# A LayerNorm's small steps moved from VectorE to GpSimd, and a weight scan's loads moved from SyncE's queue to GpSimd's

## Chip, cores and metric

The program runs on all 8 cores of one Trainium2 chip. The cores exchange nothing: each takes half of one of four sequences (2048 of 4096 tokens) and writes its own part of the output. The metric is the device time in microseconds of the slowest core.

## Reference

```python
xn = _layernorm(x, axis=-1)      # (x - mean) / sqrt(var + 1e-5), x: (4, 4096, 1024)
x = x + _L0_attn_ref(xn, ...) + _L0_ffn_ref(xn, w_gate, w_up, w_down)

def _weight_quant(w):
    scale = 1.0 / jnp.clip(jnp.mean(jnp.abs(w)), 1e-05)
    return jnp.clip(jnp.round(w * scale), -1.0, 1.0) / scale
def _act_quant(x):
    scale = 127.0 / jnp.clip(jnp.max(jnp.abs(x), axis=-1, keepdims=True), 1e-05)
    return jnp.clip(jnp.round(x * scale), -128.0, 127.0) / scale
```

The attention has a local part (a window of 128 tokens, 16 heads) and a part over 64 pooled chunks of the sequence. The feed-forward part has gate, up and down projections of 1024 by 4096 whose weights are quantized to three values and whose activations to 8 bits. Two things matter for the change: the mean of the absolute values of each of the three weights, which takes a scan of all 12.6 million numbers, and the LayerNorm with the activation's quantization.

## The kernel before

The kernel is written engine by engine. Each phase is a list of functions, one per engine, in which the programmer writes the order of the instructions and every semaphore wait. Counters cV, cS, cT and cG count finished instructions of VectorE (DVE), ScalarE (ACT), TensorE (PE) and GpSimd (POOL). The pairs dS, dG and dW count landed DMAs. `ck(label)` notes the counters at a place in the program, and `w(e, label, counter)` makes engine e wait until the counter has come to what was noted. Between phases every engine waits for everything (`full_barrier`). An engine takes its instructions strictly in the written order, so an instruction that waits holds up all behind it on that engine.

Two early phases are touched.

**pabs, the weight scan** (lines 336 to 404). Forty-eight slices of 1 MB (16 of each of gate, up and down) are loaded into two buffers `absb`. SyncE issues the loads (line 353). ScalarE sums the absolute values of each slice (line 367). The load of slice idx waits for ScalarE's work on slice idx - 2, since it takes the same buffer. Slices of gate and up are 128 x 8 pieces of 256 numbers (1 KB). Slices of down are 128 x 2 pieces of 1024 numbers (4 KB). Nothing else runs in this phase until a short sum at its end.

**pa, LayerNorm and quantization** (lines 425 to 588). Thirty-three tiles of 128 tokens by 1024 go through in order: one halo tile, 16 own tiles, 16 of the other half of the sequence (needed for pooling only). For each tile j:

- SyncE loads it into one of two buffers (line 430), once the tile two before has been normalized.
- DVE sums the rows (line 440), ACT sums the squares (line 529).
- DVE makes mean, variance (lines 443 to 451); ACT takes the square root (line 535); DVE takes the reciprocal (455), refines it by one Newton step (458 to 467), and makes the offset (470). All of these are 128 x 1 numbers, one per token, and each needs the one before it. `e.drain()` stands between them.
- DVE normalizes: for an own tile into `xnf` (478), then a copy to bf16 (482), the row maximum (484), three small steps (487 to 492), the quantized copy once ACT has rounded (500), and two copies of the transposed tile out of PSUM (514, 516). For another tile it is one instruction (506).
- PE transposes and pools. POOL stores the quantized own tile (line 580), and has nothing else to do in this phase.

DVE's line 440 for tile j + 1 stands behind all of tile j's work on DVE.

Of the kernel before, what the change touches and what calls it, by code (L numbers as in the profile page):

```python
# [14 lines left out]
D = 1024  # L15
# [13 lines left out]
EPS = 1e-5  # L29
# [35 lines left out]
def build_nc():  # L65
# [273 lines left out]
    def pabs_sync(e, ck, w):  # L339
# [4 lines left out]
        for mat in range(3):  # L344
            for sl in range(16):
# [7 lines left out]
                dSp[idx % 2].tag(e.dma_start(  # L353
# [5 lines left out]
    def pabs_scalar(e, ck, w):  # L359
        for idx in range(48):  # L360
# [29 lines left out]
    def pabs_tensor(e, ck, w):  # L390
# [10 lines left out]
        (blk.sync, pabs_pre), (blk.sync, pabs_sync),  # L401
# [31 lines left out]
    def pa_vec(e, ck, w):  # L433
        base = CK.get(("pa", "d0"))
        last_own = None
        for j, (kind, i) in enumerate(tiles):
            if base is not None and not isinstance(e, _StubEng):
                c = dSp[j % 2]
                e.wait_ge(c.h, base[c.name] + 16 * (j // 2 + 1))
            e.reduce_sum(stt[:, 0:1], xbuf[:, j % 2, :], axis=AX.X)  # L440
            w(e, "s_sq_%d" % j, cS)
            e.drain()
            e.tensor_scalar(out=mv[:, :], in0=stt[:, 0:1], scalar1=1.0 / D,
                            scalar2=None, op0=Alu.mult)
            e.tensor_scalar(out=t1[:, :], in0=stt[:, 1:2], scalar1=1.0 / D,
                            scalar2=EPS, op0=Alu.mult, op1=Alu.add)
            e.drain()
            e.tensor_scalar(out=t2[:, :], in0=mv[:, :], scalar1=mv[:, :],
                            scalar2=None, op0=Alu.mult)
            e.drain()  # L450
            cV.tag(e.tensor_tensor(out=t1[:, :], in0=t1[:, :], in1=t2[:, :],
                                   op=Alu.subtract))
            ck("v_var_%d" % j)
            w(e, "s_sqrt_%d" % j, cS)
            cV.tag(e.reciprocal(out=r0[:, :], in_=s_t[:, 0:1]))
            ck("v_r0_%d" % j)
# [12 lines left out]
            e.drain()
            e.tensor_scalar(out=t4[:, :], in0=mv[:, :], scalar1=rr[:, :],  # L470
                            scalar2=-1.0, op0=Alu.mult, op1=Alu.mult)
            e.drain()
            if j >= 2:
                w(e, "t_done_%d" % (j - 2), cT)
            if kind == "own":
                if last_own is not None:
                    w(e, "s_rnd_%d" % last_own, cS)
                e.tensor_scalar(out=xnf[:, :], in0=xbuf[:, j % 2, :],
                                scalar1=rr[:, :], scalar2=t4[:, :],
                                op0=Alu.mult, op1=Alu.add)  # L480
                e.drain()
                cV.tag(e.tensor_copy(xnb[:, j % 2, :], xnf[:, :]))  # L482
                ck("v_xnb_%d" % j)
                e.reduce_max(am[:, :], xnf[:, :], axis=AX.X,
                             apply_absolute_value=True)
                e.drain()
                e.tensor_scalar(out=am[:, :], in0=am[:, :], scalar1=1e-5,
                                scalar2=None, op0=Alu.max)
                e.drain()
                e.reciprocal(out=t3[:, :], in_=am[:, :])  # L490
                e.drain()
# [3 lines left out]
                e.drain()  # L495
                e.reciprocal(out=sxr[:, i:i + 1], in_=s_t[:, 1:2])
# [23 lines left out]
    def pa_scalar(e, ck, w):  # L520
        base = CK.get(("pa", "d0"))
        last_own = None
        for j, (kind, i) in enumerate(tiles):
# [3 lines left out]
            if j >= 1:  # L527
                w(e, "v_var_%d" % (j - 1), cV)
# [4 lines left out]
            if j >= 1:  # L533
                w(e, "v_r0_%d" % (j - 1), cV)
# [1232 lines left out]
```

## Time and profile before

| What | us |
|---|---|
| median of 3 runs | 2720.76 (2719.3 to 2792.86) |
| the profiled execution | 2730.17 |
| its span on the slowest core, core 2 | 2728.6 (other cores 2696.5 to 2725.2) |

The rows further down are of this one execution on core 2. Times in them are microseconds from the start of the span, durations microseconds or, where marked, nanoseconds. The span leaves out 1.6 us of the execution's time. The phases by time: loads of constants to 17, the weight scan to 240, LayerNorm to 512, projections and attention to 1530, gate and up to 2040, quantization of the down weight to 2180, down projection to the end.

### The profile page before, as it was taken

How to read it: one execution, taken by the hardware profiler on the slowest of the kernel's cores; microseconds unless marked ns; L12 is line 12 of the kernel's file. 1: busy time of each engine (PE TensorE's matmuls, PEld its weight loads, DVE VectorE, ACT ScalarE, POOL GpSimd, SP SyncE). 2: the span in 40 equal slices, each digit the busy share in tenths (PEclk: the TensorE clock that was granted, in tenths of full speed). 3: DMA queues.
4: the chain of work that ended last, by engine and by line, in shares of the span. 5: the costliest groups of instructions: out<-in, count | busy, mean ns of one | idle time of the engine just before them, and what ended most of it. 6: DMA issues, size and time to landing. Idle time of an engine off the chain costs nothing.

```text
span 2728.6 us, 24452 instructions; the slowest of 8 cores (2696.5 to 2728.6 us)
## 1 busy us (share of the span) xinstructions
PE 1356.9 (50%) x6982; PEld 682.8 (25%) x6982; DVE 1240.2 (45%) x2629; ACT 644.2 (24%) x1403; POOL 87.4 (3%) x109
## 2 busy tenths in 40 slices
PE   0000111279923333333557389999960355555555
PEld 0000000034812222222103234444420122222222
DVE  0002777434566666776662433433325343344433
ACT  2443222100043333333220033333224101111110
POOL 0000000001000000000001000101000000000000
PEclk9999999989955555555658589999985677667777
DMA  7884222323200000000004544444235422333320
GB/s 180 225 242 163 77 72 91 65 28 37 30 1 1 1 1 1 1 1 1 8 1 126 157 164 139 170 153 156 78 104 190 134 91 98 108 108 108 108 98 26
DMA packets 116865, 241.60 MB, mean 89 GB/s; under 512 B 26496, under 2 KB 64512, under 8 KB 114688
## 3 DMA queue, kind: packets, MB, share of 16 engines
q1 hardware_dynamic: 76912, 175.03, 20.7%
q0 software_dynamic: 39824, 65.02, 8.5%
q8 instruction: 61, 1.00, 0.2%
q14 instruction: 68, 0.56, 0.1%
HBM read 195.99 MB, written 54.53 MB: 92 GB/s over the span
## 4 chain that ended last, share of the span: by engine, by line
PE 46%; DVE 19%; DMA 13%; issue 12%; ACT 7%; DVEq 2%; SPq 0%; ACTq 0%; POOL 0%; POOLq 0%
PE pb L1447 8%; PE pb L1453 8%; PE pb L1625 5%; PE pb L1627 5%; PE pb L1077 3%; DVE am L1543 3%; DMA wdf<-wdT 2%; DMA absb<-wgT 2%; ACT tq_sb L1598 2%; PE pb L812 2%; PE pb L792 2%; PE pb L1061 2%; PE pb L775 2%; DMA absb<-wuT 2%; PE pb L1092 2%
## 5 line engine op out<-in xcount | busy, mean ns | idle before, releaser
L1447 PE MATMUL pb<-wgq,XQ 128*128 128x512 bf16 x1024 | 389.7, 381 | 31.6 <-DVE wuq L1401 31.6
L1453 PE MATMUL pb<-wuq,XQ 128*128 128x512 bf16 x1024 | 389.6, 380 | 0.0
L1614 PE MATMUL pb<-identb,xh_tm 128*128 128x128 bf16 x512 | 61.6, 305 | 346.5 <-DVE xh_tm L1561 346.3
L1625 PE MATMUL pb<-wdq,xh_fm 128*128 128x512 bf16 x512 | 214.3, 419 | 30.9 <-DVE xh_fm L1568 30.9
L1430 DVE SCALAR_TENSOR_TENSOR hwb<-pb,usc,sg_sb 128x512 f32<-128x512 f32 x128 | 96.1, 751 | 288.9 <-ACT sg_sb L1348 288.9
L1077 PE MATMUL pb<-identb,pe_sb 128*128 128x128 bf16 x512 | 74.8, 300 | 286.6 <-DVE pe_sb L1011 286.6
L1627 PE MATMUL pb<-wdq,xh_fm 128*128 128x512 bf16 x512 | 213.8, 418 | 0.0
L1598 ACT ACTIVATE tq_sb<-hrb,sh_t 128x4096 f32<-128x4096 f32 x16 | 59.3, 3707 | 493.3 <-DVE dsc_t L1554 493.3
L1348 ACT ACTIVATE sg_sb<-pb,gsc 128x512 f32<-128x512 f32 x128 | 87.8, 686 | 313.6 <-PE pb L1447 308.3
L1017 DVE CAST pt_sb<-pb 128x512 bf16<-128x512 f32 x128 | 88.5, 691 | 120.6 <-PE pb L1077 120.6
L1614 PEld LDWEIGHTS pb<-identb,xh_tm 128*128 128x128 bf16 x512 | 49.5, 138 | 362.7 <-issue 361.6
L1447 PEld LDWEIGHTS pb<-wgq,XQ 128*128 128x128 bf16 x1024 | 100.5, 98 | 153.6 <-issue 33.7
L1576 DVE SCALAR_TENSOR_TENSOR obuf<-pb,dsc_t,atl 128x512 f32<-128x512 f32 x16 | 12.0, 751 | 263.5 <-PE pb L1627 263.5
L1029 ACT ACTIVATE pe_sb<-pb,smax 128x256 bf16<-128x256 f32 x128 | 60.6, 473 | 298.8 <-DVE smax L998 293.7
L1453 PEld LDWEIGHTS pb<-wuq,XQ 128*128 128x128 bf16 x1024 | 100.5, 98 | 121.6 <-issue 1.7
L1077 PEld LDWEIGHTS pb<-identb,pe_sb 128*128 128x128 bf16 x512 | 44.4, 127 | 343.9 <-issue 343.9
L392 PE MATMUL pb<-stt,onesf 128*1 128x3 f32 x2 | 0.2, 165 | 239.8 <-DVE stt L375 239.8
L367 ACT ACTIVATE absd<-absb 128x2048 f32<-128x2048 f32 x48 | 91.6, 1909 | 114.2 <-DMA absb<-wgT 42.2
L984 DVE SCALAR_TENSOR_TENSOR pb<-pb,lmask_t 128x512 f32<-128x512 f32 x128 | 89.5, 699 | 28.4 <-PE pb L1061 28.4
L373 DVE TENSOR_REDUCE stt<-absS 128x1 f32<-128x16 f32 x1 | 0.2, 170 | 222.4 <-ACT absd L367 222.4
L556 PE MATMUL pb<-identb,xnb 128*128 128x128 bf16 x136 | 17.2, 306 | 155.7 <-DVE xnb L482 144.1
L1061 PE MATMUL pb<-k_fm,qz 128*128 128x256 bf16 x256 | 80.3, 417 | 19.5 <-DVE qz L979 15.8
(197 smaller groups left out, 2465.2 us busy)
## 6 DMA issues: line engine op xcount, KB each, us to landing
h_scr<-hwb POOLq DMA_DIRECT2D x32, 1024.0 KB, 5.8
hrb<-h_scr SPq DMA_DIRECT2D x16, 2048.0 KB, 11.2
absb<-wgT SPq DMA_DIRECT2D x16, 1024.0 KB, 7.3
absb<-wuT SPq DMA_DIRECT2D x16, 1024.0 KB, 7.2
absb<-wdT SPq DMA_DIRECT2D x16, 1024.0 KB, 5.8
wq<-wgT SPq DMA_DIRECT2D x8, 2048.0 KB, 9.9
wq<-wuT SPq DMA_DIRECT2D x8, 2048.0 KB, 12.2
wdf<-wdT SPq DMA_DIRECT2D x32, 512.0 KB, 4.3
```

The lines of the kernel that those rows point to most:

```text
L367: cS.tag(e.activation(out=absd[:, idx % 2, :], in_=absb[:, idx % 2, :], func=AFT.Abs, accum_out=absS[:, idx:idx + 1]))
L984: nstt = cV.tag(e.scalar_tensor_tensor(out=pb[bs][:, :], in0=pb[bs][:, :], scalar=0.125, in1=mk, op0=Alu.mult, op1=Alu.add))
L1017: cV.tag(e.tensor_copy(pt_sb[:, p, :], pb[3 * (p2 % 2) + 1][:, :]))
L1061: inst = e.matmul(pb[bs][:, 256 * sub:256 * sub + 256], qz[:, sub, 128 * qt:128 * qt + 128], k_fm[:, c, 128 * qt:128 * qt + 256], start=Tr ...
L1077: inst = e.matmul(pb[3 * (p2 % 2) + 1][:, 128 * q4:128 * q4 + 128], pe_sb[:, p2 % 4, 128 * q4:128 * q4 + 128], identb[:, :], start=True, s ...
L1430: cV.tag(e.scalar_tensor_tensor(out=hwb[:, g4 % 2, it % 4, :], in0=pb[2 + tt % 2][:, :], scalar=usc[:, tt:tt + 1], in1=sg_sb[:, :], op0=Al ...
L1447: inst = e.matmul(bg[:, :], XQ[:, kk, 128 * tt:128 * tt + 128], wgq[:, nt % 2, kk, :], start=(kk == 0), stop=(kk == 7))
L1453: inst = e.matmul(bu[:, :], XQ[:, kk, 128 * tt:128 * tt + 128], wuq[:, nt % 2, kk, :], start=(kk == 0), stop=(kk == 7))
L1598: cS.tag(e.activation(out=tq_sb[:, :], in_=hrb[:, tt % 2, :], func=AFT.Copy, scale=sh_t[:, tt % 2:tt % 2 + 1], bias=C_RND))
L1614: inst = e.matmul(bnk[:, 128 * u:128 * u + 128], xh_tm[:, 128 * kc:128 * kc + 128], identb[:, :], start=True, stop=True)
L1625: e.matmul(bd0[:, :], xh_fm[:, kk, :], wdq2[:, kk, 0:512], start=(kk == 0), stop=(kk == 31))
L1627: inst = e.matmul(bd1[:, :], xh_fm[:, kk, :], wdq2[:, kk, 512:1024], start=(kk == 0), stop=(kk == 31))
```

## The change

Four edits:

1. In pabs the 48 loads are issued by POOL in place of SyncE (`dWp` counts them). Their waits and shapes are the same.
2. In pa the small LayerNorm steps go from DVE to POOL: mean, variance, the Newton step and the offset, nine instructions of 128 x 1 per tile. POOL waits for its own counter between those that depend on each other. DVE keeps the row sum and one reciprocal.
3. The reciprocal now comes ahead of the square root: DVE takes 1/(var + eps) into `stt[:, 5:6]`, ACT takes its root into `r0`.
4. In the own tiles `e.drain()` gives way to a wait of DVE for its own counter, and the last reciprocal (`sxr`) becomes a product of the row maximum and 1/127.

```diff
-                dSp[idx % 2].tag(e.dma_start(
+                dWp[idx % 2].tag(e.dma_start(
...
-        (blk.sync, pabs_pre), (blk.sync, pabs_sync),
+        (blk.gpsimd, pabs_pre), (blk.gpsimd, pabs_sync),
...
-            e.reduce_sum(stt[:, 0:1], xbuf[:, j % 2, :], axis=AX.X)
-            w(e, "s_sq_%d" % j, cS)
-            e.drain()
...
-            w(e, "s_sqrt_%d" % j, cS)
-            cV.tag(e.reciprocal(out=r0[:, :], in_=s_t[:, 0:1]))
...
+            cV.tag(e.reduce_sum(stt[:, 0:1], xbuf[:, j % 2, :], axis=AX.X))
+            ck("v_rsum_%d" % j)
+            w(e, "g_var_%d" % j, cG)
+            cV.tag(e.reciprocal(out=stt[:, 5:6], in_=t1[:, :]))
+            ck("v_rc_%d" % j)
+            w(e, "g_ln_%d" % j, cG)
...
-                e.drain()
+                e.wait_ge(cV.h, nxn)
...
-                e.reciprocal(out=sxr[:, i:i + 1], in_=s_t[:, 1:2])
+                n3 = cV.tag(e.tensor_scalar(out=sxr[:, i:i + 1], in0=am[:, :],
+                                            scalar1=1.0 / 127.0, scalar2=None,
+                                            op0=Alu.mult))
...
-            w(e, "v_var_%d" % j, cV)
+            w(e, "v_rc_%d" % j, cV)
             if j >= 1:
-                w(e, "v_r0_%d" % (j - 1), cV)
-            cS.tag(e.activation(out=s_t[:, 0:1], in_=t1[:, :], func=AFT.Sqrt))
+                w(e, "g_ln_%d" % (j - 1), cG)
+            cS.tag(e.activation(out=r0[:, :], in_=stt[:, 5:6], func=AFT.Sqrt))
...
     def pa_gp(e, ck, w):
         for j, (kind, i) in enumerate(tiles):
+            w(e, "v_rsum_%d" % j, cV)
+            w(e, "s_sq_%d" % j, cS)
+            e.tensor_scalar(out=mv[:, :], in0=stt[:, 0:1], scalar1=1.0 / D,
+                            scalar2=None, op0=Alu.mult)
+            n1 = cG.tag(e.tensor_scalar(out=t1[:, :], in0=stt[:, 1:2],
+                                        scalar1=1.0 / D, scalar2=EPS,
+                                        op0=Alu.mult, op1=Alu.add))
+            e.wait_ge(cG.h, n1)
+            n2 = cG.tag(e.tensor_scalar(out=t2[:, :], in0=mv[:, :],
+                                        scalar1=mv[:, :], scalar2=None,
+                                        op0=Alu.mult))
+            e.wait_ge(cG.h, n2)
+            n3 = cG.tag(e.tensor_tensor(out=t1[:, :], in0=t1[:, :], in1=t2[:, :],
+                                        op=Alu.subtract))
+            ck("g_var_%d" % j)
+            w(e, "s_sqrt_%d" % j, cS)
...
+            cG.tag(e.tensor_scalar(out=t4[:, :], in0=mv[:, :], scalar1=rr[:, :],
+                                   scalar2=-1.0, op0=Alu.mult, op1=Alu.mult))
+            ck("g_ln_%d" % j)
             if kind == "own":
                 w(e, "v_xq_%d" % j, cV)
```

What stands in a row on DVE in pa, for an own tile from its row sum to its normalization, before (`stt` holds the sums, `mv` the mean, `r_72` the reciprocal root, `t_67` to `t_70` are scratch; what an instruction waits for stands in brackets):

```order
L440 TENSOR_REDUCE stt<-xbuf 128x1 [waits dSb]
L443 TENSOR_SCALAR mv<-stt 128x1 [waits cS]
L445 TENSOR_SCALAR t_67<-stt 128x1
L448 TENSOR_SCALAR t_68<-mv 128x1
L451 TENSOR_TENSOR t_67<-t_67,t_68 128x1
L455 RECIPROCAL r_72<-s_t 128x1 [waits cS]
L458 TENSOR_SCALAR t_69<-r_72 128x1
L461 TENSOR_SCALAR t_69<-t_69,t_67 128x1
L464 TENSOR_SCALAR t_69<-t_69 128x1
L467 TENSOR_SCALAR rr<-r_72,t_69 128x1
L470 TENSOR_SCALAR t_70<-mv,rr 128x1
L478 TENSOR_SCALAR xnf<-xbuf,rr,t_70 128x1024
```

The same place on DVE after the change, one tile later in the program so that all of its waits stand there, up to the quantized copy:

```order
L440 TENSOR_REDUCE stt<-xbuf 128x1 [waits dSa]
L443 RECIPROCAL stt<-t_67 128x1 [waits cG]
L451 TENSOR_SCALAR xnf<-xbuf,rr,t_70 128x1024 [waits cG,cT,cS]
L455 CAST xnb<-xnf 128x1024 [waits cV]
L457 TENSOR_REDUCE am<-xnf 128x1
L460 TENSOR_SCALAR am<-am 128x1 [waits cV]
L464 RECIPROCAL t_69<-am 128x1 [waits cV]
L466 TENSOR_SCALAR s_t<-t_69 128x1 [waits cV]
L469 TENSOR_SCALAR sxr<-am 128x1
L475 TENSOR_SCALAR xqb<-qtmp 128x1024 [waits cS]
```

Nine instructions have left DVE between the row sum and the normalization, and DVE waits for POOL's counter twice there. On POOL the tile is now this row, where before only the store stood:

```order
L555 TENSOR_SCALAR mv<-stt 128x1 [waits cV,cS]
L557 TENSOR_SCALAR t_67<-stt 128x1
L561 TENSOR_SCALAR t_68<-mv 128x1 [waits cG]
L565 TENSOR_TENSOR t_67<-t_67,t_68 128x1 [waits cG]
L569 TENSOR_SCALAR t_69<-r_72 128x1 [waits cS]
L573 TENSOR_SCALAR t_69<-t_69,t_67 128x1 [waits cG]
L577 TENSOR_SCALAR t_69<-t_69 128x1 [waits cG]
L580 TENSOR_SCALAR rr<-r_72,t_69 128x1 [waits cG]
L584 TENSOR_SCALAR t_70<-mv,rr 128x1 [waits cG]
L589 DMA xq_scr<-xqb 128x1024 [waits cV]
```

Seven of these ten begin with a wait for POOL's own counter or for ACT's root, and the store of tile j stands between tile j's steps and those of tile j + 1. In the weight scan the loads stand on POOL, ahead of its first LayerNorm step:

```order
L353 DMA absb<-wgT 128x8x256 x2
L353 DMA absb<-wgT 128x8x256 [waits cS] x14
L353 DMA absb<-wuT 128x8x256 [waits cS] x16
L353 DMA absb<-wdT 128x2x1024 [waits cS] x16
L256 UNCONDITIONAL_BRANCH
```

The same four rows of loads have left SyncE's queue; each load waits for the same counter as before.

## Rows read from the trace of the kernel before

**Rows 1.** The page, part 1: busy time by engine.

```profile
PE 1356.9 (50%) x6982; PEld 682.8 (25%) x6982; DVE 1240.2 (45%) x2629; ACT 644.2 (24%) x1403; POOL 87.4 (3%) x109
```

**Rows 2.** Busy time by stretch: scan of gate, of down; own tiles.

```profile
core 2: us, PE busy (x) PEld busy (x) DVE busy (x) ACT busy (x) POOL busy (x), PEclk, DMA share, GB/s
17.00:103.00 86.00, 0.00 (x0) 0.00 (x0) 0.00 (x0) 33.00 (x32) 0.00 (x0) 1.00 0.77 206
...
176.00:238.00 62.00, 0.00 (x0) 0.00 (x0) 0.00 (x0) 31.32 (x33) 0.00 (x0) 1.00 0.81 265
...
257.00:434.00 177.00, 29.83 (x160) 15.80 (x160) 129.73 (x342) 39.54 (x67) 8.79 (x16) 1.00 0.21 72
```

**Rows 3.** Weight scan: one buffer's turn, in order of time (start, us, what).

```profile
63.12 1.91 ACT L367 ACTIVATE absd<-absb 128x2048 f32<-128x2048 f32 x1 [1.69 <-DMA absb<-wgT]
64.93 0.19 ACT L367 ACTIVATION_READ_ACCUMULATOR absd<-absb 128x1 f32 x1
65.19 22.71 SPq L353 DMA_DIRECT2D absb<-wgT  x6
...
71.62 1.91 ACT L367 ACTIVATE absd<-absb 128x2048 f32<-128x2048 f32 x1 [1.72 <-DMA absb<-wgT]
...
DMA to landing us min/median/max: 4.9/6.8/13.2
```

**Rows 4.** Own tile, in order of time: start, us, engine, line.

```profile
320.73 1.21 DVE L440 TENSOR_REDUCE stt<-xbuf 128x1 f32<-128x1024 f32 x1
...
322.30 0.21 DVE L448 TENSOR_SCALAR t<-mv 128x1 f32<-128x1 f32 x1
322.59 0.16 DVE L451 TENSOR_TENSOR t<-t,t 128x1 f32<-128x1 f32 x1
322.90 0.20 ACT L535 ACTIVATE s_t<-t 128x1 f32<-128x1 f32 x1 [3.11 <-DVE t L451]
323.20 0.16 DVE L455 RECIPROCAL r<-s_t 128x1 f32<-128x1 f32 x1 [0.45 <-ACT s_t L535]
...
325.00 0.81 DVE L478 TENSOR_SCALAR xnf<-xbuf,rr,t 128x1024 f32<-128x1024 f32 x1 [0.21 <-issue]
...
327.78 0.15 DVE L487 TENSOR_SCALAR am<-am 128x1 f32<-128x1 f32 x1
328.00 0.16 DVE L490 RECIPROCAL t<-am 128x1 f32<-128x1 f32 x1
```

**Rows 5.** Other tile, in order of time.

```profile
450.58 1.21 DVE L440 TENSOR_REDUCE stt<-xbuf 128x1 f32<-128x1024 f32 x1
...
454.78 0.81 DVE L506 TENSOR_SCALAR xnb<-xbuf,rr,t 128x1024 bf16<-128x1024 f32 x1
...
455.51 1.21 DVE L440 TENSOR_REDUCE stt<-xbuf 128x1 f32<-128x1024 f32 x1
```

**Rows 6.** POOL and DVE: the same MEMSET, and POOL's start behind DVE.

```profile
0.53 0.10 POOL L66 MEMSET const-float32-1.0<- 128x1 f32 x1
...
16.76 0.06 DVE L326 MEMSET onesf<- 128x1 f32 x1
...
318.92 0.69 DVE L500 TENSOR_SCALAR xqb<-qtmp 128x1024 bf16<-128x1024 f32 x1 [1.22 <-ACT qtmp L541]
...
320.15 0.54 POOL L580 DMA_DIRECT2D xq_scr<-xqb  x1 [10.41 <-DVE xqb L500]
```

**Rows 7.** Down projection: DVE steps that wait for DVE's own semaphore.

```profile
2214.71 0.15 DVE L1546 TENSOR_SCALAR t<-am 128x1 f32<-128x1 f32 x1
2214.97 0.16 DVE L1549 RECIPROCAL t<-t 128x1 f32<-128x1 f32 x1
```

**Rows 8.** DMA issues: KB each, median us from issue to landing.

```profile
h_scr<-hwb POOLq DMA_DIRECT2D x32, 1024.0 KB, 5.8
...
xbuf<-x_own SPq DMA_DIRECT2D x16, 512.0 KB, 3.3
...
attn_scr<-attn_buf POOLq DMA_DIRECT2D x16, 512.0 KB, 3.0
```

More of the change, by code:

```diff
@@ L477, in pa_vec @@
                     w(e, "s_rnd_%d" % last_own, cS)
[L478 to L481, printed above, removed]
+                nxn = cV.tag(e.tensor_scalar(out=xnf[:, :], in0=xbuf[:, j % 2, :],
+                                             scalar1=rr[:, :], scalar2=t4[:, :],
+                                             op0=Alu.mult, op1=Alu.add))
+                e.wait_ge(cV.h, nxn)
                 cV.tag(e.tensor_copy(xnb[:, j % 2, :], xnf[:, :]))
                 ck("v_xnb_%d" % j)
[L484 to L491, printed above, removed]
+                nam = cV.tag(e.reduce_max(am[:, :], xnf[:, :], axis=AX.X,
+                                          apply_absolute_value=True))
+                e.wait_ge(cV.h, nam)
+                n1 = cV.tag(e.tensor_scalar(out=am[:, :], in0=am[:, :],
+                                            scalar1=1e-5, scalar2=None,
+                                            op0=Alu.max))
+                e.wait_ge(cV.h, n1)
+                n2 = cV.tag(e.reciprocal(out=t3[:, :], in_=am[:, :]))
+                e.wait_ge(cV.h, n2)
                 cV.tag(e.tensor_scalar(out=s_t[:, 1:2], in0=t3[:, :],
@@ L527, in pa_scalar @@
             if j >= 1:
-                w(e, "v_var_%d" % (j - 1), cV)
+                w(e, "g_var_%d" % (j - 1), cG)
             cS.tag(e.activation(out=sqd[:, j % 2, :], in_=xbuf[:, j % 2, :],
@@ L577, in pa_gp @@
         for j, (kind, i) in enumerate(tiles):
+            w(e, "v_rsum_%d" % j, cV)
[4 more added lines that the diff above has]
+                                        scalar1=1.0 / D, scalar2=EPS,
+                                        op0=Alu.mult, op1=Alu.add))
+            e.wait_ge(cG.h, n1)
[7 more added lines that the diff above has]
+            w(e, "s_sqrt_%d" % j, cS)
+            n5 = cG.tag(e.tensor_scalar(out=t3[:, :], in0=r0[:, :],
+                                        scalar1=r0[:, :], scalar2=None,
+                                        op0=Alu.mult))
+            e.wait_ge(cG.h, n5)
+            n6 = cG.tag(e.tensor_scalar(out=t3[:, :], in0=t3[:, :],
+                                        scalar1=t1[:, :], scalar2=None,
+                                        op0=Alu.mult))
+            e.wait_ge(cG.h, n6)
+            n7 = cG.tag(e.tensor_scalar(out=t3[:, :], in0=t3[:, :], scalar1=-0.5,
+                                        scalar2=1.5, op0=Alu.mult, op1=Alu.add))
+            e.wait_ge(cG.h, n7)
+            n8 = cG.tag(e.tensor_scalar(out=rr[:, :], in0=r0[:, :],
+                                        scalar1=t3[:, :], scalar2=None,
+                                        op0=Alu.mult))
+            e.wait_ge(cG.h, n8)
+            cG.tag(e.tensor_scalar(out=t4[:, :], in0=mv[:, :], scalar1=rr[:, :],
+                                   scalar2=-1.0, op0=Alu.mult, op1=Alu.mult))
+            ck("g_ln_%d" % j)
             if kind == "own":
```

30 lines of the change are left out of this document (1 added, 29 removed).

## The prediction

> **What bounds the kernel now.** I read the page first, then the busy time by stretch, then the two touched phases in order of time, then POOL's own rows. The page shows no single bound: PE is busy for half of the span and POOL for 3% [rows 1]. So each phase has to be read for itself, and only two are touched. The barrier after each phase lets no gain or loss of one be taken up by the next.
>
> In the weight scan, from 17 to about 238 us, only ACT computes, some 33 us of the first 86, and the 16 DMA engines are busy for 0.77 to 0.81 of the time at 206 GB/s (1 KB pieces) and 265 GB/s (4 KB pieces) [rows 2]. One turn of a buffer: ACT starts at 63.12 and ends at 65.12, SyncE issues the next load into that buffer at 65.19, and ACT starts on it at 71.62 [rows 3]. The turn is 8.5 us here, of which 2.0 are ACT and 6.4 the load; over the phase it is 221 us / 24 = 9.2 us, since each buffer turns 24 times. Two loads are in flight, and landing takes 6.8 us at the median [rows 3]. So the bound is a loop of load latency, shared DMA time and ACT, and any delay between ACT's end and the first byte may lengthen it.
>
> In the tile phase DVE is busy for 129.7 of 177 us in the own tiles [rows 2], and there is hardly a gap on it that isn't a wait within the chain. From the end of the row sum (320.73 + 1.21 = 321.94) to the normalization at 325.00 an own tile spends 3.06 us on 128 x 1 steps [rows 4]. Another tile spends 454.78 - 451.79 = 2.99 us, of a period of 455.51 - 450.58 = 4.93 us [rows 5]. Everything there hangs in one line: the next row sum stands behind the normalization on DVE, so what this stretch loses or gains counts 33 times in full.
>
> **The change part by part.** Taking nine instructions off DVE doesn't shorten the line by itself. Each tile still needs them one after the other, DVE has nothing else in its queue that could run meanwhile, and DVE now stands waiting behind POOL where it worked before. What decides is whether a step on POOL, with its wait, is shorter than one on DVE.
>
> The steps on DVE take 0.15 us where both factors are numbers in the instruction, 0.21 where one is read from memory, 0.16 for the subtraction [rows 4, 7]. Eight steps of POOL lie in line: one of 0.15, one of 0.21, the subtraction, then four of 0.21 and one of 0.15 for root, Newton and offset. That is 1.51 us at DVE's durations. The ninth (mean) runs ahead of the first; I allow 0.07 for issuing it.
>
> How long POOL takes for them no row shows. From below: a MEMSET of 128 x 1 takes POOL 0.10 us, and DVE 0.06 [rows 6]. The steps read and compute, so they can't well be shorter than 0.10. I take the ratio of these two rows, 1.67, as the nearest thing to a price of the same kind of work: 1.51 x 1.67 = 2.52 us. Of the waits: a DVE step that waits for DVE's own counter starts 2214.97 - 2214.86 = 0.11 us behind the end of the other [rows 7]; I take 0.11 for each of the eight waits in front of a POOL step, 0.88 us. POOL to DVE happens twice, at the 0.10 that ACT to DVE takes; DVE's reciprocal is 0.16, DVE to ACT 0.15, ACT's root 0.20 [rows 4].
>
> Sum: 0.07 + 2.52 + 0.88 + 0.20 + 0.16 + 0.15 + 0.20 = 4.18 us, against 3.06 and 2.99. That is +1.12 for 16 own tiles and +1.19 for 17 others: 17.9 + 20.2 = **+38 us**.
>
> The bounds: with every step at MEMSET's 0.10 the sum is 0.80 + 1.66 = 2.46 us, a gain of 0.60 and 0.53 a tile, -19 us. From above: POOL starts its store at 320.15, 0.54 us behind the end of DVE's line 500 at 319.61 [rows 6], where DVE or ACT start within 0.15. If each of eight POOL steps started that late, the sum would be 4.18 + 8 x 0.43 = 7.62 us, +152 us. I stay near the low end because a store has addresses to work out before it shows and a small step hasn't.
>
> The Trainium skill, in "GPSIMD Engine Reference", section "Engine selection", puts two-input elementwise work on GpSimd at about half of VectorE's speed and one-input work near par. No row here shows either for 128 x 1. By a factor of two on all eight, which is an estimate from that page, the sum would be 16 us higher.
>
> Moving the reciprocal ahead of the root changes no count: DVE, ACT, then on, as before, only with POOL on both sides. Its cost is in the sum. The store of the quantized tile stands on POOL between two tiles. It starts at 320.15 and takes 0.54 [rows 6]; DVE's next row sum ends at 321.94 [rows 4], so POOL is free 1.25 us before it is wanted. If that cover went, each own tile would lose the rest of the store.
>
> Own counter in place of the drain, in the own tiles: from line 487 to line 490 it is 0.22 us with a drain [rows 4], from line 1546 to 1549 0.26 with a semaphore [rows 7], so 0.03 to 0.04 more for each of four waits: 0.12 x 16 = **+2 us**. The bound from below is nothing. The new form of `sxr` is hidden: DVE waits 1.22 us for ACT's rounding right behind it [rows 6]. The loads of the tiles get more time than before, not less.
>
> The weight scan: SyncE issues 0.07 us behind ACT's end [rows 3], POOL starts 0.54 us behind its releaser [rows 6]. That is 0.47 us more in each turn, 24 x 0.47 = 11 us if none of it is hidden. Some is, since two loads share the engines and a load that starts later meets less of the other. I take **+10 us**. From below nothing, since the DMA engines are busy for four fifths anyway. From above: 0.5 MB issued by POOL land in 3.0 us and 1 MB in 5.8 [rows 8], 187 GB/s for the second half; at that rate the 50.3 MB of the scan take 269 us in place of 221, +48 us. Those two are writes to HBM; SyncE's 0.5 MB read takes 3.3 [rows 8], no less than POOL's write, and so I stay near the latency term.
>
> The Trainium skill says in "DMA: Bandwidth & Descriptors", section "Issuing engines are not separate DMA queues", that all issuing engines feed the same 16 DMA engines and that the issuer saves only its own time. By that the scan would change by nothing, and the whole sum would be +40 us, 2761.
>
> Total: 38 + 2 + 10 = +50 us. The profiled execution took 2730.2 us, of which the span is 2728.6; with 50 more it would be 2780. It lies 9.4 us above the median of the runs shown, 2720.8, and I put the same 50 on that: **2771 us**, 1.8% more. A measurement of this kernel can tell about 2%, 54 us, from no change.
>
> **The rivals.**
>
> *POOL's steps are as cheap as its MEMSET (not slower).* Place: between row sum and normalization. It decides below an average of 0.285 us for step and wait together, where 0.78 + 8 x 0.285 comes to the 3.06 of now. For it: the only small POOL work in the trace is that short. Against: it neither reads nor waits. With steps of 0.10, -19 + 2, and a scan that hides its delay: 2704 us. Chance 0.15.
>
> *POOL is slow to start.* If the delay of 0.54 us stands at only the two entries from other engines, that is 2 x 0.43 x 33 = 28 us more, +78 in all, 2799 us; at all eight waits it would be 2771 + 114 = 2885. For it: the delay is in the trace, at a store for which POOL had long been idle. Against: that row is a DMA issue. Chance 0.20.
>
> *POOL takes twice DVE's time for each step.* The eight steps come to 2 x 1.51 = 3.02 us, 0.50 more a tile than in my sum, and with the rest unchanged to 2771 + 16 = 2787 us. For it: the ratio 1.67 rests on an instruction that reads nothing, and reading is what the steps add. Against: no row. The page "GPSIMD Engine Reference" of the Trainium skill, quoted above, would make it so for two-input work alone. Chance 0.10.
>
> *Loads issued by POOL are slower in themselves.* The scan runs at 187 GB/s: 38 + 2 + 48 = +88, 2809 us. For it: the 1 MB stores of rows 8. Against: they go the other way. Chance 0.10.
>
> **How the numbers follow.** My forecast has 0.45, with a range of its own of 2745 to 2795 from the uncertainty of a step by 0.1 us either way (8 x 0.1 x 33 = 26). About 0.05 of it lies over 2%. Slower by over 2%: 0.20 + 0.10 + 0.10 + 0.05 = 0.45. Faster by over 2% would need more than both lower bounds give, so 0.03 for what I don't see. Within 2%: the rest, 0.52. The range for 8 in 10 runs from 2708, most of the cheap case, to 2845, between the two prices of the slow start.
>
> **What would show it.** In the profile after: nine POOL rows a tile; from the row sum's end to the normalization about 4.2 us in place of 3.06; the period of another tile about 6.1 us in place of 4.93; the tile phase some 40 us longer; the scan some 10 us longer with POOL's issues 0.5 us behind ACT's ends; all later phases as they are. I am wrong if POOL's start-to-start spacing of waiting steps is under 0.3 or over 0.5 us, if the scan changes by more than 20 us, or if a phase that wasn't touched moves.

## The result, and the profile after

The changed kernel took 2796.53 us at the median of 8 runs (2793.37 to 2800.53), the kernel before 2721.79 at the median of 8 runs beside it. The ratio is 1.0274 with a 95% interval of 1.0262 to 1.0286: about 75 us more, slower by over 2%. The forecast was 50 us more. Here and below a median is over all executions of a kernel, while a ratio leaves out those in which the cores of one die show a lower granted clock than the others and the time is some per cent longer.

The profiled execution took 2798.17 us with a span of 2796.6 on the slowest core, core 3 (2775.4 to 2789.3 on the others). Its page, part 1, answers to [rows 1]:

```profile
PE 1356.5 (49%) x6982; PEld 682.8 (24%) x6982; DVE 1186.6 (42%) x2332; ACT 644.6 (23%) x1403; POOL 200.0 (7%) x454
```

DVE has 297 instructions fewer, which is nine for each of the 33 tiles, and is busy for 54 us less. POOL is busy for 113 us more: some 72 for the nine steps a tile (33 x 2.17, from the durations below) and 39 for issuing the 48 loads. The steps came back on POOL at 1.3 times what they had cost on DVE, and neither engine's busy share says anything about the 75 us. For that the phases have to be set side by side. In each of the two profiles I took, on all eight cores, the start of ACT's last sum in the scan, the first and the last row sum (line 440), and the span:

| Mean of the 8 cores, us | before | after | more |
|---|---|---|---|
| start of the last ACT sum of the scan | 226.7 | 249.1 | +22.4 |
| from there to the first row sum | 8.4 | 8.2 | -0.2 |
| first row sum to last row sum | 258.9 | 305.7 | +46.8 |
| last row sum to the end of the span | 2217.1 | 2221.8 | +4.7 |
| span | 2711.1 | 2784.8 | +73.7 |

The last stretch isn't touched by the change. In ten of the profiles below, in which it is untouched as well, it lasts 2217.9 to 2223.6, so its 4.7 us are no finding; the profile of before lies just under that group. Two places are left: the scan and the tiles. In the tiles all eight cores agree within 1 us.

The tiles first. An own tile of core 3 in order of time; the columns are start, duration, engine, line, and in brackets the idle time before and what ended it. It answers to [rows 4]:

```profile
337.81 0.61 POOL L589 DMA_DIRECT2D xq_scr<-xqb  x1 [6.47 <-DVE xqb L475]
338.39 1.21 DVE L440 TENSOR_REDUCE stt<-xbuf 128x1 f32<-128x1024 f32 x1
339.83 0.21 POOL L555 TENSOR_SCALAR mv<-stt 128x1 f32<-128x1 f32 x1 [1.41 <-DVE stt L440]
340.11 0.20 POOL L557 TENSOR_SCALAR t<-stt 128x1 f32<-128x1 f32 x1
340.48 0.28 POOL L561 TENSOR_SCALAR t<-mv 128x1 f32<-128x1 f32 x1 [0.17 <-POOL t L557]
340.91 0.19 POOL L565 TENSOR_TENSOR t<-t,t 128x1 f32<-128x1 f32 x1
341.20 0.16 DVE L443 RECIPROCAL stt<-t 128x1 f32<-128x1 f32 x1 [1.60 <-POOL t L565]
341.51 0.20 ACT L510 ACTIVATE r<-stt 128x1 f32<-128x1 f32 x1 [4.07 <-DVE stt L443]
341.89 0.28 POOL L569 TENSOR_SCALAR t<-r 128x1 f32<-128x1 f32 x1 [0.79 <-ACT r L510]
342.33 0.28 POOL L573 TENSOR_SCALAR t<-t,t 128x1 f32<-128x1 f32 x1 [0.17 <-POOL t L569]
342.78 0.19 POOL L577 TENSOR_SCALAR t<-t 128x1 f32<-128x1 f32 x1 [0.16 <-POOL t L573]
343.13 0.28 POOL L580 TENSOR_SCALAR rr<-r,t 128x1 f32<-128x1 f32 x1 [0.17 <-POOL t L577]
343.58 0.26 POOL L584 TENSOR_SCALAR t<-mv,rr 128x1 f32<-128x1 f32 x1 [0.17 <-POOL rr L580]
344.09 0.81 DVE L451 TENSOR_SCALAR xnf<-xbuf,rr,t 128x1024 f32<-128x1024 f32 x1 [2.73 <-POOL t L584]
```

The row sum ends at 338.39 + 1.21 = 339.60 and the normalization starts at 344.09: 4.49 us in place of 3.06. DVE stands still for all of it but the 0.16 of its reciprocal, and has nothing in its queue that it could do in the meantime. The reader can count three kinds of thing on POOL: a step with two numbers in the instruction takes 0.19 to 0.21, one that reads a factor from memory 0.26 to 0.28, and before each step that depends on another on POOL there is 0.15 to 0.17 of idle. The store (line 589) starts at 337.81, is over at 338.42, and POOL is wanted at 339.60: it stays hidden.

Another tile, from one row sum to the next, answers to [rows 5]. Only the ends are shown; the eleven rows between read as above:

```profile
520.49 1.21 DVE L440 TENSOR_REDUCE stt<-xbuf 128x1 f32<-128x1024 f32 x1
...
525.67 0.26 POOL L584 TENSOR_SCALAR t<-mv,rr 128x1 f32<-128x1 f32 x1 [0.17 <-POOL rr L580]
526.11 0.81 DVE L481 TENSOR_SCALAR xnb<-xbuf,rr,t 128x1024 bf16<-128x1024 f32 x1 [2.66 <-POOL t L584]
526.84 1.21 DVE L440 TENSOR_REDUCE stt<-xbuf 128x1 f32<-128x1024 f32 x1
```

The chain is 526.11 - 521.70 = 4.41 us in place of 2.99 and the period 6.35 in place of 4.93: both +1.42, so the whole delay is passed on.

Now the scan. One buffer's turn, answering to [rows 3]:

```profile
62.40 1.91 ACT L367 ACTIVATE absd<-absb 128x2048 f32<-128x2048 f32 x1 [0.86 <-DMA absb<-wgT]
64.21 0.18 ACT L367 ACTIVATION_READ_ACCUMULATOR absd<-absb 128x1 f32 x1
64.95 0.88 POOL L353 DMA_DIRECT2D absb<-wgT  x1 [1.98 <-ACT absd L367]
...
72.78 1.91 ACT L367 ACTIVATE absd<-absb 128x2048 f32<-128x2048 f32 x1 [1.09 <-DMA absb<-wgT]
```

ACT is through at 64.39 and POOL starts 0.56 behind it, where SyncE started 0.07 behind. This turn is 10.4 us (72.78 - 62.40) in place of the 8.5 of [rows 3]; single turns differ, and over the phase the mean turn grew by 22.4 / 24 = 0.93 us. From issue to landing a load now takes 7.2 us at the median of this core, in place of 6.8 on the slowest core of before, and issuing it keeps POOL busy for 0.88 us (0.70 for the pieces of 4 KB). By stretch, answering to [rows 2] (columns as there: start:end, length, PE, PEld, DVE, ACT, POOL busy, PE clock, DMA share, GB/s):

```profile
17.00:103.00 86.00, 0.00 (x0) 0.00 (x0) 0.00 (x0) 31.20 (x31) 14.32 (x16) 1.00 0.66 195
182.00:258.00 76.00, 0.00 (x0) 0.00 (x0) 0.00 (x0) 34.32 (x35) 11.24 (x16) 1.00 0.63 227
```

The DMA engines are busy for 0.66 and 0.63 of the time in place of 0.77 and 0.81. They aren't working longer; they wait more often. One more line has changed, the page's count of DMA packets (before it was 116865, of which 64512 under 2 KB):

```profile
DMA packets 92290, 241.61 MB, mean 86 GB/s; under 512 B 26496, under 2 KB 31744, under 8 KB 90112
```

The 32 loads of gate and up are 32,768 pieces of 1 KB. Issued by POOL, they are counted as 8,192 packets of 4 KB. That alone should have helped, if the number of packets mattered.

### The profile page after: what moved, and what is told of

Its sections match the earlier page's. It is cut to its first block, busy times and chain, and to the rows that moved or that the text cites. A ratio compares the mean times of both kernels' runs of the same rounds, so it can differ in the third digit from the quotient of the medians.

```text
span 2796.6 us, 24531 instructions; the slowest of 8 cores (2775.4 to 2796.6 us)
## 1 busy us (share of the span) xinstructions
PE 1356.5 (49%) x6982; PEld 682.8 (24%) x6982; DVE 1186.6 (42%) x2332; ACT 644.6 (23%) x1403; POOL 200.0 (7%) x454
## 4 chain that ended last, share of the span: by engine, by line
PE 45%; DVE 19%; issue 14%; DMA 12%; ACT 7%; POOL 3%; DVEq 1%; SPq 0%; POOLq 0%; ACTq 0%
PE pb L1456 8%; PE pb L1462 8%; PE pb L1634 5%; PE pb L1636 4%; PE pb L1086 3%; DVE am L1552 2%; DMA absb<-wgT 2%; ACT tq_sb L1607 2%; PE pb L821 2%; DMA absb<-wuT 2%; PE pb L801 2%; PE pb L784 2%; PE pb L1070 2%; DMA wdf<-wdT 2%; DMA absb<-wdT 2%
```

## The experiments

My theories before the runs. A: the tiles cost their chain (POOL's steps with their waits, counted in full), and the scan costs the late start of each load. B, the rival in the scan: POOL's loads are slower in themselves, whatever their start. Every ratio is against the kernel before in the same sitting, with its 95% interval. "Row sums" is the distance from the first to the last row sum, "scan" the start of the last ACT sum, both means over the 8 cores.

### Which part costs what: `scan_pool`, `tiles_pool`, `own_waits`

`scan_pool` is the kernel before with edit 1 alone; `tiles_pool` is the changed kernel with edit 1 undone:

```diff
# tiles_pool, against the changed kernel
-                dWp[idx % 2].tag(e.dma_start(
+                dSp[idx % 2].tag(e.dma_start(
...
-        (blk.gpsimd, pabs_pre), (blk.gpsimd, pabs_sync),
+        (blk.sync, pabs_pre), (blk.sync, pabs_sync),
```

> Only edit 1: the 48 loads of the weight scan are issued by POOL, the LayerNorm is as before. Theory A (the scan's share of the loss is the lengthening of each buffer's turn, seen in the two profiles as 20 us on the slowest core and 22 us on the mean core): +20 to +28 us, tile phase unchanged at 259.0 us from first to last row sum. Rival B (the scan costs only the late start, 24 x 0.47 us, the rest of the difference is scatter between executions): +8 to +13 us.

> Only edits 2 to 4: the small LayerNorm steps on POOL, the scan's loads on SyncE as before. Theory A (the tile phase loses 305.7 - 258.9 us whatever the scan does, and the two parts add): +47 us, and with scan_pool's it sums to +75 within 5 us. Rival B (the parts overlap or help each other, for instance by the spread of the cores at the start of the tile phase): the sum is off by more than 8 us.

Measured: `scan_pool` 2748.35 us, ratio 1.0098 (1.0079 to 1.0117), about +26; scan 249.5, row sums 260.0. `tiles_pool` 2775.62 us, ratio 1.0198 (1.0177 to 1.022), about +54; scan 225.1, row sums 306.6. The parts add up to 80 where the whole is 75, just outside the 5 us that I had allowed and inside the 8 of the rival; by their intervals, 5 to 6 us either way on each part, that is the same. There is no coupling between them, as the barrier makes it. Each of the two profiles shows its own phase changed by as much as in the whole change, and the other one as before.

`own_waits` is the kernel before with edit 4 alone, DVE's small steps of the chain staying on DVE:

```diff
-                e.drain()
+                e.wait_ge(cV.h, nxn)
...
-                e.reciprocal(out=sxr[:, i:i + 1], in_=s_t[:, 1:2])
+                n3 = cV.tag(e.tensor_scalar(out=sxr[:, i:i + 1], in0=am[:, :],
+                                            scalar1=1.0 / 127.0, scalar2=None,
+                                            op0=Alu.mult))
```

> Only the own tiles' new waits: DVE waits for its own counter in place of the drain, and sxr is a product. All small steps stay on DVE. Theory A (0.03 to 0.04 us more for each of four waits): tile phase +2 us, time +2 us. Rival B (these waits carry a third of the loss per own tile, 12.51 against 10.95 us): tile phase +8 us or more.

Measured: 2730.32 us, ratio 1.0023 (1.0005 to 1.004); row sums 262.1, +3.2 us. Most own tiles take 11.07 us in place of 10.95, +0.12 to +0.13 where I had 0.12. Five of the sixteen, the same ones on every core, take 11.3 to 11.5, where before only one stood out (11.23); in one of them the mean starts 0.45 us behind the row sum instead of 0.08. I didn't find out why, and it is worth under 2 us in all.

### Is it the steps themselves: `tiles_pool_x4`

`tiles_pool` with four more dependent steps on POOL in each tile (a product with 1.0):

```diff
+            nx = cG.tag(e.tensor_scalar(out=t3[:, :], in0=t3[:, :],
+                                        scalar1=onesf[:, 0:1],
+                                        scalar2=None, op0=Alu.mult))
+            e.wait_ge(cG.h, nx)
# four times
```

> tiles_pool with four more dependent steps on POOL in each tile (t3 times 1, read from memory, each followed by POOL's wait for its own counter). Theory A (a POOL step with its wait costs 0.45 us on the path, and everything in the tile phase hangs in one line): 4 x 0.45 x 33 = +59 us over tiles_pool, row sum to row sum +1.78 us a tile. Rival B (the line has slack, for instance where DVE waits for ACT): less than +45 us.

Measured: 2850.63 us, ratio 1.0447 (1.0388 to 1.0507); row sums 363.5, which is 56.9 us more than in `tiles_pool`, 1.78 for each of 32 distances, 0.445 for each added step. In the timeline of POOL alone:

```profile
346.19 0.28 POOL L580 TENSOR_SCALAR t<-t,onesf 128x1 f32<-128x1 f32 x1 [0.17 <-POOL t L577]
346.63 0.28 POOL L583 TENSOR_SCALAR t<-t,onesf 128x1 f32<-128x1 f32 x1 [0.17 <-POOL t L580]
347.08 0.28 POOL L586 TENSOR_SCALAR t<-t,onesf 128x1 f32<-128x1 f32 x1 [0.17 <-POOL t L583]
347.53 0.28 POOL L589 TENSOR_SCALAR t<-t,onesf 128x1 f32<-128x1 f32 x1 [0.17 <-POOL t L586]
```

They start 0.445 us apart, 0.28 of work and 0.17 of wait, and all of it goes to the end of the phase. So theory A holds for the tiles: nothing of POOL's chain is hidden. The times say this less sharply: by the two ratios they are 68 us apart, with 17 either way, and the two profiled executions are 59 us apart.

### The scan: a late start or slow loads

`scan_sp_late`: SyncE issues as before, but each load waits for a small POOL step that waits for ACT. The load starts late and is SyncE's own.

```diff
-                w(e, "sq_%d" % (idx - 2), cS)
+                w(e, "gm_%d" % (idx - 2), cG)
...
+    def pabs_gp(e, ck, w):
+        for idx in range(46):
+            w(e, "sq_%d" % idx, cS)
+            cG.tag(e.tensor_scalar(out=lateb[:, idx:idx + 1],
+                                   in0=onesf[:, 0:1], scalar1=onesf[:, 0:1],
+                                   scalar2=None, op0=Alu.mult))
+            ck("gm_%d" % idx)
```

> Loads of the scan stay on SyncE, but each waits for one small POOL step that itself waits for ACT, so that each starts about 0.45 us later (entry 0.2, step 0.28). LayerNorm as before. Theory A (a turn of a buffer is a loop of latencies, so a late start counts nearly in full, 24 turns): scan +8 to +12 us, that is half of what POOL's issue costs. Rival B (the shared DMA engines hide a late start, and all of POOL's 22 us is slower transfer): +0 to +4 us.

Measured: 2736.45 us beside 2736.62 for the kernel before in that sitting, ratio 1.0032 (0.9998 to 1.0066); scan 230.1, where six profiles with SyncE's early loads have 223.6 to 227.2, 225.3 in the mean. In order of time:

```profile
66.23 0.19 ACT L376 ACTIVATION_READ_ACCUMULATOR absd<-absb 128x1 f32 x1
66.59 0.28 POOL L363 TENSOR_SCALAR lateb<-onesf 128x1 f32<-128x1 f32 x1 [5.27 <-ACT absd L376]
66.94 3.71 SPq L354 DMA_DIRECT2D absb<-wgT  x2
```

The load starts 66.94 - 66.42 = 0.52 us behind ACT's end, 0.45 later than before. Over 24 turns that would be 10.8 us; the scan lasts 4.8 longer, between the 8 to 12 of theory A and the 0 to 4 of the rival. Less than half of the delay counts. The rest comes back as a shorter landing: 6.27 us in the mean of all loads and cores, in place of 6.44 to 6.59 in those six profiles. My reasoning in the prediction that a load which starts later meets less of the other is right, but the price is 5 us and not 10, and it doesn't explain the 24 that `scan_pool` costs against the same six profiles.

`scan_sp4` and `scan_pool4`: four buffers in place of two, issued by SyncE and by POOL. Between the two only the issuer differs in the program; the packets then differ too, since POOL's for gate and up are of 4 KB.

```diff
-    absb = AT("absb", [128, 2, 2048], F32, Q0)
+    absb = AT("absb", [128, 4, 2048], F32, BIG0)
...
-                w(e, "sq_%d" % (idx - 2), cS)
+                w(e, "sq_%d" % (idx - 4), cS)
```

> Scan from SyncE with four buffers in place of two, so that three loads are in flight while ACT works. If the scan is bound by latency, the 50.3 MB come at the rate of the DMA engines or HBM: at 300 GB/s 168 us in place of 221, -40 to -55 us. If the engines' 0.8 busy share is already the limit, -5 us or less.

> The same four buffers with the loads issued by POOL. Theory A (what POOL's issue costs is latency before the first byte and nothing else): within 4 us of the four-buffer scan from SyncE. Rival B (loads issued by POOL run at a lower rate): 10 us or more slower than that one.

Measured: `scan_sp4` 2692.46 us, ratio 0.9864 (0.9793 to 0.9935), scan 191.9, 33 us less than the 225.3 of the early loads with two buffers, where I expected 40 to 55. `scan_pool4` 2690.51, ratio 0.9862 (0.9786 to 0.9938), scan 188.8. The same stretch of both, SyncE's first, on the slowest core of each:

```profile
17.00:170.00 153.00, 0.00 (x0) 0.00 (x0) 0.00 (x0) 79.41 (x79) 0.00 (x0) 1.00 0.96 277
```

```profile
17.00:170.00 153.00, 0.00 (x0) 0.00 (x0) 0.00 (x0) 81.37 (x81) 36.30 (x44) 1.00 0.95 283
```

With four loads in flight the DMA engines are busy for 0.95 to 0.96, and loads issued by POOL move 283 GB/s against SyncE's 277. For down, where both have packets of 4 KB, a slice takes 2.97 us from SyncE and 3.01 from POOL in the mean of the cores. So POOL's loads aren't slower in rate: theory B falls in the form that I gave it (187 GB/s). What is different is latency, and it costs only while two buffers leave no room for it. The Trainium skill says in "DMA: Bandwidth & Descriptors", section "Issuing engines are not separate DMA queues", that the DMAs of all issuing engines run on the same 16 DMA engines, and that issuing from several engines at once saves only the sequencer time of the issue. By that the issuer should make no difference. With four buffers the runs agree, within 3 us. With two they don't: the same change of issuer costs 24 us.

`scan_sp_4k`: two buffers, SyncE, but gate and up cut into pieces of 4 KB like down's, to see what the packets are worth:

```diff
-                    src = wg3[:, :, 256 * sl:256 * sl + 256]
+                    src = wg3[:, 2 * (sl // 4):2 * (sl // 4) + 2,
+                              1024 * (sl % 4):1024 * (sl % 4) + 1024]
```

> Scan from SyncE with two buffers, but the slices of gate and up are cut as 128 x 2 pieces of 4 KB, as those of down are, in place of 128 x 8 of 1 KB. The sums are the same. If the piece is what makes gate and up slower than down (4.7 against 3.9 us a slice in the trace of before), 32 x 0.8 = -25 us. If it is something else, such as which part of HBM both read, no change.

Measured: 2716.58 us, ratio 0.9936 (0.9902 to 0.9969); scan 216.8, -8.5 us where I expected about -25. A miss in size: my 4.7 us a slice was that of core 2, the slowest one. In the mean of the cores gate and up take 4.43 us a slice before and down 3.91, a difference of 0.5 and not 0.8. With pieces of 4 KB all three take the same, 4.09, 4.08 and 4.06. So the difference was the piece: gate and up gained 0.35 a slice, and down, whose loads are unchanged, lost 0.15 (it has 3.9 to 4.0 in the other profiles with early loads).

`xload_pool` asks for POOL's latency at another kind of load: the tiles' loads (0.5 MB, 128 pieces of 4 KB) from POOL, the stores from SyncE, the scan as before. It was run once.

```diff
-        (blk.sync, pa_pre), (blk.sync, pa_sync), (blk.vector, pa_vec),
-        (blk.scalar, pa_scalar), (blk.tensor, pa_tensor), (blk.gpsimd, pa_gp),
+        (blk.gpsimd, pa_pre), (blk.gpsimd, pa_sync), (blk.vector, pa_vec),
+        (blk.scalar, pa_scalar), (blk.tensor, pa_tensor), (blk.sync, pa_gp),
```

> The disputed latency by itself: the tile phase as before, but its 33 loads of 512 KB are issued by POOL and its 16 stores by SyncE. Two buffers are two tiles ahead, so the time hardly changes. Theory A (a load issued by POOL takes about 1 us longer from issue to landing whatever else is in flight): landing 4.1 to 4.4 us in place of 3.2 to 3.3. Rival B (the longer landing of the scan comes from two large loads meeting on the engines): 3.2 to 3.5 us.

Measured: 2727.38 us; the loads land in 3.94 us in the mean of all loads and cores, in place of 3.69 to 3.76 in the twelve other profiles with two tile buffers. That is about +0.2, where I had offered 0 and 1. Issuing one takes POOL 0.53 us, SyncE 0.33. Row sums 259.1: hidden.

**Closing the sum of the scan.** A turn of a buffer grows by what the start is later and by what the landing is longer. In the mean over all turns and cores the issue starts 0.07 us behind ACT's end before and 0.58 after, and a load lands in 6.57 us before and 6.97 after (6.98 in `scan_pool`). So 0.51 + 0.40 = 0.91 us, over 24 turns 21.9, against 22.4 measured. A late start alone, as in `scan_sp_late`, shortens the landing to 6.27 and costs 5 us; against that state a POOL load lands 0.7 us later, over 24 turns 17 us.

The packets in the traces show where that sits. Take the loads that start when no other load of their queue is under way. The first packet of a tile's load starts 1.0 us behind the start of its issue from SyncE and 1.27 from POOL (256 loads each). For gate and up it starts 1.30 behind in `scan_sp_late`, and 1.82 and 1.93 behind in the changed kernel and `scan_pool` (30, 45 and 43 loads). From the first packet to the landing there is no such difference: 2.7 and 2.6 for the tile, 5.6 and 5.5 to 5.8 in the scan. What comes later, 0.3 for the tile and 0.5 to 0.6 in the scan, is about what the issue itself takes longer on POOL: 0.53 against 0.33 for a tile (128 pieces), 0.88 against 0.37 for gate and up (1024 pieces). What POOL does in that time, these runs don't tell.

### Taking the chain off the path: `ahead`, `ahead_scan4`, `ahead3_scan4`

If nothing of the chain is hidden, it should be. In `ahead` the row sum, POOL's steps and ACT's root of tile j + 1 run beside the work of tile j; the scan is as before.

```diff
# DVE, own tile j, against tiles_pool
                 cV.tag(e.tensor_copy(xnb[:, j % 2, :], xnf[:, :]))
                 ck("v_xnb_%d" % j)
+                v_sum(j + 1)
                 nam = cV.tag(e.reduce_max(am[:, :], xnf[:, :], axis=AX.X,
...
+                v_rc(j + 1)
                 w(e, "s_rnd_%d" % j, cS)
```

> Small LayerNorm steps on POOL as in the change, scan as before, but one tile ahead: DVE's row sum and reciprocal of tile j + 1, ACT's squares and root of tile j + 1 and POOL's steps for it stand before or beside tile j's maximum, rounding and copies. Theory A (POOL's steps cost time only because DVE has nothing to do while they run): an own tile takes DVE's own 8.1 us and ACT's 1.3 us of rounding in line, 8.6 to 9.2 us in place of 12.5; another tile POOL's line of some 4.6 us in place of 6.3; tile phase 215 to 230 us in place of 306, and 35 us less than before. Rival B (POOL's steps slow DVE down when both work, or the new order brings new waits as long): 250 us or more.

Measured: 2691.1 us, ratio 0.9894 (0.9835 to 0.9952); row sums 226.2, in place of 306.6 in `tiles_pool` and 258.9 before. An own tile takes 8.21 us, less than the 8.6 that I gave as the least: DVE is busy for 6.2 of them and not for the 8.1 that I had counted.

```profile
336.09 1.21 DVE L444 TENSOR_REDUCE stt<-xbuf 128x1 f32<-128x1024 f32 x1
...
337.22 1.21 DVE L472 TENSOR_REDUCE am<-xnf 128x1 f32<-128x1024 f32 x1
337.54 0.21 POOL L590 TENSOR_SCALAR mv<-stt 128x1 f32<-128x1 f32 x1 [2.68 <-DVE stt L444]
...
340.98 0.69 DVE L491 TENSOR_SCALAR xqb<-qtmp 128x1024 bf16<-128x1024 f32 x1 [1.61 <-ACT qtmp L549]
341.14 0.68 POOL L615 TENSOR_SCALAR rr<-r,t 128x1 f32<-128x1 f32 x1 [0.17 <-POOL t L612]
...
344.30 1.21 DVE L444 TENSOR_REDUCE stt<-xbuf 128x1 f32<-128x1024 f32 x1
```

DVE now works on tile j while POOL works from 337.54 on for tile j + 1. The other tiles gained less than expected, 5.8 us where I had 4.6. DVE waits there for a load:

```profile
418.90 1.22 DVE L444 TENSOR_REDUCE stt<-xbuf 128x1 f32<-128x1024 f32 x1 [2.46 <-DMA xbuf<-x_other]
...
420.04 0.81 DVE L497 TENSOR_SCALAR xnb<-xbuf,rr,t 128x1024 bf16<-128x1024 f32 x1
420.35 0.57 POOL L590 TENSOR_SCALAR mv<-stt 128x1 f32<-128x1 f32 x1 [1.42 <-DVE stt L444]
420.98 6.18 SPq L430 DMA_DIRECT2D xbuf<-x_other  x2
...
424.76 1.22 DVE L444 TENSOR_REDUCE stt<-xbuf 128x1 f32<-128x1024 f32 x1 [2.53 <-DMA xbuf<-x_other]
```

The loop is closed by the buffers: the normalization of tile j frees one, SyncE loads tile j + 2 into it at 420.98, and the row sum of tile j + 2 at 424.76 has to run before tile j + 1 is normalized behind it on DVE. With two buffers, looking ahead by a tile turns a hidden load into the bound.

`ahead_scan4` adds to `ahead` the four buffers of `scan_sp4` and the pieces of 4 KB of `scan_sp_4k` (the same lines of diff), issued by SyncE. It puts together what had gained, and asks again what the pieces are worth once the engines are full.

> ahead, with the scan from SyncE in four buffers and 4 KB pieces. Theory A (the two parts are separate, with a barrier between): the tile phase of ahead, and a scan of 35 to 45 us less than before; together some -75 us. Rival B (the four-buffer scan was already at the DMA engines' limit, so pieces of 4 KB add nothing over scan_sp4): scan -34 us as there.

Measured: 2644.71 us, ratio 0.9709 (0.9678 to 0.974); scan 172.3, 54 us less than before, where I expected 35 to 45, and 20 less than `scan_sp4`; gate and up have all of these 20, 3.15 us a slice in place of 3.8. So the pieces matter: by 20 us where four loads keep the DMA engines full, by 8 where two leave them idle for part of the time.

`ahead3_scan4` adds a third buffer for the tiles:

```diff
-    xbuf = AT("xbuf", [128, 2, D], F32, Q0)
+    xbuf = AT("xbuf", [128, 3, D], F32, R0)
```

> ahead_scan4 with three buffers for the tile loads in place of two. In ahead another tile takes 5.80 us, more than the 4.93 of before and the 4.6 that were expected, because the row sum of tile j + 1 stands in front of the normalization that frees a buffer, so the load (3.7 us), the row sum and the normalization follow one another. Theory A (that loop sets the period): with a third buffer it falls to POOL's own line, 4.6 to 4.9 us, tile phase 206 to 213 us in place of 227, -15 to -20 us against ahead_scan4. Rival B (POOL's line beside DVE's normalization is already as long, 5.6 us or more): -5 us or less.

Measured: 2637.43 us, ratio 0.9675 (0.9587 to 0.9763); row sums 211.8 in place of 227.5. DVE's wait for the load is gone and most of the other tiles take 4.85 to 4.87 us. The bound is POOL's own row again:

```profile
369.43 0.81 DVE L501 TENSOR_SCALAR xnb<-xbuf,rr,t 128x1024 bf16<-128x1024 f32 x1 [1.51 <-POOL t L623]
369.53 0.77 POOL L594 TENSOR_SCALAR mv<-stt 128x1 f32<-128x1 f32 x1 [0.28 <-POOL t L623]
...
374.30 0.81 DVE L501 TENSOR_SCALAR xnb<-xbuf,rr,t 128x1024 bf16<-128x1024 f32 x1 [1.51 <-POOL t L623]
```

Of the 15.7 us that the phase gained the median shows 7, and the intervals of the two versions overlap. In this profile the phases behind the tiles take 2230.9 us, where the ten profiles named above have 2217.9 to 2223.6; why, stays open. Either version beats both kernels: 3.3% under the kernel before for this one, 2.9% for `ahead_scan4`. Not tried was the same look-ahead with the small steps left on DVE, so whether POOL is worth anything there isn't known.

## Why the prediction was right in direction and short by a third

The time fell into the range (2708 to 2845), and on the slower side of the 2% line, to which I had given 0.45 against 0.52 for a change within 2%; the likeliest case, 2771, was 25 us low. Of these the scan has 12 (22.4 for 10), the tiles 7 (46.8 for 40), and the rest lies in the untouched phases, within their scatter. Step by step:

- *"Everything there hangs in one line."* Right, and shown: `tiles_pool_x4` passed on 0.445 us for each added step, all of it; the periods of both kinds of tile grew by what the chain grew.
- *Eight steps at 1.67 times DVE's durations, 2.52 us.* Too much. They take 0.20 + 0.28 + 0.19 + 0.28 + 0.28 + 0.19 + 0.28 + 0.26 = 1.96 us, 1.3 times DVE's 1.51. The ratio of two MEMSETs overstated it.
- *0.11 us for each of eight waits, 0.88 us.* Of the tiles' sum this is the term that failed. A step that waits for POOL's own counter starts 0.15 to 0.17 behind the end of the one before it, the entry from DVE costs 0.23 (339.60 to 339.83) and from ACT 0.18 (341.71 to 341.89): six, one and one make 1.40 us. The 0.11 was DVE's price for its own counter [rows 7], and POOL's is half as much again or more.
- *0.07 for the mean that runs ahead, 0.20 for two exits to DVE.* The mean holds the variance back by 0.28 (339.83 to 340.11), where on DVE the same two steps start 0.07 apart, and the exits take 0.10 and 0.25. Together the two last points cost 0.52 + 0.21 + 0.15, the steps gave back 0.56, which leaves some +0.31 a tile, 10 us over 33 tiles; the distance of first to last row sum shows 7 of them. The errors were of both signs, and the sum came out nearer than its terms.
- *Own counter in place of the drain, +2 us.* Right: 0.13 for each own tile against 0.12. The product in place of the reciprocal and the store on POOL are hidden, as said.
- *The scan, +10 us.* This is the step that failed most: it came to 22.4, beyond the 20 us that I had set as my limit. The late start, 0.54, was read rightly (0.56 measured), but alone it costs 5 us. I had no term for a longer landing, which makes up the other 17 to 19; by the packets it lies before a load's first packet. [rows 8] show POOL's issues only as stores and SyncE's only as loads, and I took their likeness (3.0 and 3.3 us) as a sign against a longer landing, which it wasn't. The trace of before does have loads that POOL issues, in a later phase, which I left out:

```profile
wv_b<-qkv_w POOLq DMA_DIRECT2D x4, 512.0 KB, 6.1
```

Issuing one of them takes POOL 0.87 us, and it lands in 6.1 where SyncE's tile load of the same size takes 3.3. It goes in packets of 512 bytes and not of 4 KB, so the row gives no clean price, but it spoke for the rival. The upper bound of +48 did cover it.

The rivals. *As cheap as MEMSET*: falls, the spacing of dependent steps is 0.35 to 0.45 and not under 0.285. *Slow to start*: falls at the entries, which take 0.23 and 0.18 and not 0.54; 0.54 belongs to a DMA issue and holds in the scan. *Twice DVE's time*: falls, the ratio is 1.3. The Trainium skill puts two-input work on GpSimd at about half of VectorE's speed ("GPSIMD Engine Reference", "Engine selection"). The one step with two inputs, the subtraction, takes 0.19 us on POOL and 0.16 on DVE, so for 128 x 1 the trace doesn't agree. *Loads slower in themselves*: as a rate it falls (`scan_pool4`); as a latency it holds in part, and is the larger part of my error in the scan.

Of the signs that I named, the nine rows a tile, the longer tile phase, the unchanged later phases and the late issue are there; the scan's change went past its sign of being wrong. Chain and period came out at 4.49 and 6.35 for the 4.2 and 6.1 predicted.

## What to carry to other kernels

Where an engine waits on a chain of tiny steps, as here, moving them to an idle engine takes busy time off it and adds to the chain, unless the engine is given other work in the meantime. The gain is in the order: with the same POOL steps the kernel was 2% slower while they stood in the chain and 1% faster once they ran a tile ahead. A scan that waits for its loads with two buffers pays for added latency, though not in full: 5 of 11 us for a late start, 24 with POOL's later first packet as well. The tile loads, which have room, hid theirs. A DMA share of 0.77 in a phase that does nothing but load told that more buffers have something to win: here two more gave 33 us.

## What the runs showed of the hardware that was not expected

- POOL stands still beside some of DVE's instructions. In `ahead` the step at 341.14 takes 0.68 us beside DVE's line 491, where it takes 0.28 alone; the one at 420.35 takes 0.57 and in `ahead3_scan4` 0.77, where it takes 0.21. The Trainium skill, in "SBUF — State Buffer", section "Who interferes with whom", says that DVE and GpSimd share one pair of ports under an exclusive lock. The trace agrees: each time POOL's step starts while a `tensor_scalar` of DVE on 128 x 1024 runs, and ends 0.06 to 0.15 us behind it. Beside DVE's row sums, its maxima and its copies out of PSUM, POOL's steps keep their 0.19 to 0.28. In the changed kernel it doesn't show, because DVE waits while POOL works.
- Pieces of 1 KB leave POOL's queue as packets of 4 KB (32,768 become 8,192), and leave SyncE's as they are. With two buffers this was worth less than POOL's longer latency.
- In the scan with two buffers, loads that start 0.45 us later cost 0.2 us a turn; more than half comes back in a shorter landing. Loads issued by POOL land later because their first packet starts 0.3 to 0.6 us later, and then move as fast as SyncE's.
- Two loads of 1 MB in flight kept the DMA engines busy for 0.77 to 0.81, four for 0.96, which took 33 us off a scan of 225.
